# Attention at 1250 nodes: the value products of a head pair in one piece every second step, not in halves every step

### What is the reference?

```python
scores = jnp.einsum('bhqd,bhkd->bhqk', q, k) / jnp.sqrt(jnp.float32(D_K))
attn = jax.nn.softmax(scores, axis=-1)
out = jnp.einsum('bhqk,bhkd->bhqd', attn, v)
out = out.transpose(0, 2, 1, 3).reshape(B, S, D_MODEL)
return out @ wo
```

### What was edited?

`prob_v` loses its parameter for the half. It is now called only in the odd steps (1, 3, 5, 7), where it computes all ten key tiles of a pair; in the even steps there is none. The instructions are the same in number and shape, and the pair is complete at the end of the same odd step as before. Its waits stand in front of the whole, so they now count the copies of the steps before the odd step.

```diff
-            def prob_v(t, c, half, step_t, step_h):
-                if half == 0:
-                    for who, freed in (("act", tr_act), ("dve", tr_dve)):
-                        pe.wait_ge(freed, taken(step_t, who, place(step_t, step_h, 0)))
-                    if c == 0 and not first(t):
-                        pe.wait_ge(a_norm, t)
-                for k in range(TILES // 2 * half, TILES // 2 * (half + 1)):
+            def prob_v(t, c, step_t, step_h):
+                for who, freed in (("act", tr_act), ("dve", tr_dve)):
+                    pe.wait_ge(freed, taken(step_t, who, place(step_t, step_h, 0)))
+                if c == 0 and not first(t):
+                    pe.wait_ge(a_norm, t)
+                for k in range(TILES):
                     for i in range(2):
                         h = 2 * c + i
                         last = mm(psPV[DHEAD * i:DHEAD * (i + 1), c, :], vals[:, k, DHEAD * h:DHEAD * (h + 1)],
                                   probT[h % 4][:, k, :], start=k == 0, stop=k == TILES - 1)
-                if half == 1:
-                    last.then_inc(a_pv, 1)
+                last.then_inc(a_pv, 1)
...
-                if h < 4 and not first(t):
-                    prob_v(t - 1, (h + 4) // 2, h % 2, t, h)
-                elif h >= 4 and not drain(t):
-                    prob_v(t, (h - 4) // 2, h % 2, t, h)
+                if h in (1, 3) and not first(t):
+                    prob_v(t - 1, (h + 4) // 2, t, h)
+                elif h in (5, 7) and not drain(t):
+                    prob_v(t, (h - 4) // 2, t, h)
```

### What does the profiler show before the change?

One profiled execution on the slowest core, in us unless ns is written; L12 is line 12 of the kernel. 1 busy time (PEld: TensorE's weight loads), 2 busy tenths in 40 slices (PEclk: granted clock), 3 DMA queues, 4 the chain that ended last, 5 costly groups with the idle time before them and its releaser, 6 DMA issues.

```text
span 1062.5 us, 21685 instructions
## 1 busy us (share of the span) xinstructions
PE 983.2 (93%) x7404; PEld 706.4 (66%) x7404; DVE 667.8 (63%) x1956; ACT 451.7 (43%) x1033; POOL 203.7 (19%) x347
## 2 busy tenths in 40 slices
PE   2999998989999999888999599998999999999997
PEld 2555566656677667678787355547787777877775
DVE  8799553399999999970222444307666666656553
ACT  4444511134555555552212233316555544654552
POOL 2111000144666666662000000000000000000000
PEclk9999999999999999998999899999999999999999
DMA  5600100000000000400000053100000000000000
GB/s 142 160 1 2 39 22 1 11 11 12 11 10 10 10 10 10 152 4 2 1 2 1 2 150 79 35 0 1 11 0 10 10 10 3 6 10 10 10 0 20
DMA packets 23399, 26.29 MB, mean 25 GB/s; under 512 B 7746, under 2 KB 14146, under 8 KB 23340
## 3 DMA queue, kind: packets, MB, share of 16 engines
q1 hardware_dynamic: 23340, 25.48, 8.7%
HBM read 19.06 MB, written 2.56 MB: 20 GB/s over the span
## 4 chain that ended last, share of the span: by engine, by line
PE 60%; DVE 24%; issue 6%; ACT 4%; DMA 3%; POOL 1%; DVEq 1%; SPq 1%; ACTq 0%; POOLq 0%
PE ps L1718 11%; PE ps L2011 7%; PE ps L1928 6%; PE ps L1996 6%; DVE i L1336 5%; PE ps L1725 4%; PE ps L1738 4%; PE ps L1971 4%; DVE work L1366 4%; DVE v L1334 4%; PE ps L1623 3%; PE ps L1972 3%; DVE z L1364 3%; PE ps L1612 3%; DVE nmax L1505 3%
## 5 line engine op out<-in xcount | busy, mean ns | idle before, releaser
L1045 ACT ACTIVATE adj<-ps,nmax 125x226 f32<-125x226 f32 (+3 forms) x160 | 123.5, 777 | 143.1 <-DVE nmax L1505 74.0
L1505 DVE TENSOR_REDUCE nmax<-ps 125x1 f32<-125x1250 f32 x80 | 115.7, 1446 | 35.2 <-PE ps L1972 34.3
L1996 PEld LDWEIGHTS ps<-ident,adj 125*125 125x125 f32 x800 | 118.3, 187 | 17.3 <-DVE wC L1521 0.5
L1996 PE MATMUL ps<-ident,adj 125*125 125x125 f32 x800 | 128.1, 274 | 0.7 <-DVE wC L1521 0.3
L1718 PE MATMUL ps<-wD,colB 128*125 128x512 f32 x200 | 91.2, 598 | 6.1 <-ACT regB L1060 4.4
L769 POOL COPY adj<-rinv 125x512 f32<-125x512 f32 x10 | 6.1, 613 | 443.3 <-DVE rinv L1543 443.3
L1971 PE MATMUL ps<-adj,regA 128*125 128x512 f16 (+2 forms) x240 | 85.9, 358 | 3.0 <-ACT adj L1045 2.9
L1972 PE MATMUL ps<-adj,regA 128*125 128x512 f16 (+2 forms) x240 | 81.1, 338 | 0.0
L1718 PEld LDWEIGHTS ps<-wD,colB 128*125 128x125 f32 x200 | 36.1, 187 | 49.3 <-issue 43.2
L1336 DVE FIND_INDEX8 i<-v,work 125x8 uint32<-125x256 f32 x160 | 64.0, 420 | 0.0
L1334 DVE MAX8 v<-work 125x8 f32<-125x256 f32 x160 | 55.3, 412 | 10.6 <-ACT work L887 10.6
(11 more groups left out here) (256 smaller groups left out, 2089.5 us busy)
## 6 DMA issues: line engine op xcount, KB each, us to landing
xres<-in_x SPq DMA_DIRECT2D x10, 250.0 KB
out_x<-adj SPq DMA_DIRECT2D x10, 250.0 KB
regA<-in_x SPq DMA_DIRECT2D x1, 2000.0 KB
adj<-adj SPq DMA_DIRECT2D x8, 208.5 KB, 4.1
wA<-in_Wl0T SPq DMA_DIRECT2D x1, 1024.0 KB, 12.7
wB<-in_Wr0T SPq DMA_DIRECT2D x1, 1024.0 KB, 5.5
wC<-in_Wl1T SPq DMA_DIRECT2D x1, 1024.0 KB, 22.4
wD<-in_Wr1T SPq DMA_DIRECT2D x1, 1024.0 KB, 18.7
```

Of the source, the lines that this page charges most:

```text
L1045: nc.scalar.activation(probs[h % 2][:, lo:hi], psScore(h % 2)[:, lo:hi], ACT.Exp, bias=nmax[0:ROWS, h:h + 1], accum_out=psum_p[0:ROWS, i, ...
L1505: nc.vector.tensor_reduce(nmax[0:ROWS, h:h + 1], psScore(h % 2), X, ALU.max, negate=True).then_inc(a_max, 1)
L1996: last = tr(psTP[bank][:, ROWS * (k - lo):ROWS * (k - lo + 1)], probs[h % 2][:, ROWS * k:ROWS * (k + 1)], idr)
```

### What were the times without the change?

| | before |
|---|---|
| median of 3 runs | 1065.87 us (1064.33 to 1066.55) |
| the profiled execution's own time | 1064.7 us |
| its span | 1062.5 us |
| granted TensorE clock over the span | 0.987 |
| TensorE busy (matmuls) | 983.2 us, 93% |
| VectorE busy | 667.8 us, 63% |
| ScalarE busy | 451.7 us, 43% |
| stretch 735 to 1025 us (attention, 290 us): TensorE / VectorE / ScalarE busy | 281.54 / 182.77 / 151.97 us |

### Faster or slower?

The edit cost 1.9% of the run time.

The changed kernel takes 1085.48 us (median of 4 runs, 1082.54 to 1087.84) against 1065.1 us in the runs of before: slower by 1.9%, ratio 1.0188 with a 95% interval of 1.0159 to 1.0218.

The account below looks back on a forecast made before the run. TensorE was taken to bound the attention, but only just, its third score part waiting for the chain. Nine tiles at +1.85 us (16.7), the first tile 1.2 and the drain up to 1 made 19 us: 1085 us, range 1073 to 1098.

Parts of the forecast that it names:

- Slack: Step 6 to 7: the chain frees the third score part after 3.05 us; TensorE came to it 0.5 us later.
- the gain in front of the wait: Step 6 to 7: 1.35 us leave the even step, but TensorE must wait for the chain, so only 0.45 us is gained.
- The price of the second half: Odd step: it takes over the half product and pays 1.05 us; step 6 to 7 then loses 0.6 us.
- the 0.3 us assumed: Pair of even and odd step: without waits, one product in one piece would save 0.3 us.
- The output product: Step 4 to 5: it starts behind a ScalarE copy that follows the same chain, so nothing is gained: +1.05 us.
- The extra turn: Step 2 to 3: it covers the chain and its own wait shrinks: about -0.5 us.
- The sum: Whole attention: +1.85 us a tile; nine tiles 16.7, first tile's two boundaries 1.2, drain up to 1: 19 us.
- The other side: Third score part not held, the chain running earlier: 38 pairs save 0.3 us each, 1055 us; chance of faster 0.06.

### Why was the prediction right?

**The main cause.** A tile of 125 queries takes eight steps, one for each head. TensorE computes the scores of each head in three column parts, and the third part of one head must wait until VectorE has taken the row maximum of the head before and ScalarE its first exponential. Moving half of the value products out of the even steps made TensorE come to the third part of the odd steps before that chain had freed it. In the changed kernel that part starts 3.08 us after the third part of the step before, with 0.66 us of recorded idle time ended by ScalarE; the chain, up to ScalarE's read behind that exponential, ends at 3.02 us. With the maximum cut from 1.45 to 0.42 us (taken over 256 of the 1250 scores) the whole products ran 4.15 us faster than the halves (1055.41 against 1059.56 us) instead of 20 us slower. So the cost was this chain, with what hangs on it, and not the product in one piece.

**Slack was read from one step, and it held.** The forecast took the chain as 3.05 us and TensorE's own time from third part to third part as 3.53, so 0.5 us to spare, and said that the change takes 1.35 us out in front of the wait and puts 1.05 behind it. The chain's times, 936.90 and 939.93, are 3.03 us apart and not 3.05; the third part starts 0.06 us behind the chain's end, where the forecast's 3.05 leaves 0.02. With its own times (940.43 less 939.95) the gain in front of the wait would have been 0.48 us and not the 0.45 that it wrote, so that 0.45 also came out is partly luck. The sizes are small against the 0.5 us of slack, and the mechanism stands. Between steps 6 and 7 the first score of the odd step came 1.32 us sooner (1.79 to 0.47), the third part only 0.45 (3.53 to 3.08). Between steps 0 and 1, where VectorE's sum of the exponentials stands in the chain too, it came 0.36 sooner (3.54 to 3.18). Moving just 0.42 us, with three key tiles in the even step and seven in the odd in place of five and five, changed the pair of steps 6 and 7 by 0.02 us: below the slack, the move was free.

**The price of the second half was a little small.** This is the part of the product that the odd step takes over. Forecast at 1.05 us a pair, it measured 1.13 (3.57 to 4.70 from third part to third part). Where nothing was held, with the short maximum, the odd step took 4.65; the remaining 0.05 came only where the third part starts right behind the chain: there the transposes start 0.30 us behind the third part (954.58 to 954.88) and not 0.24. The four pairs cost 2.04 us a tile, 0.19 more than the forecast 1.85, and 0.14 of that is in the two pairs where this price is met in full (0.76 for 0.7, 0.68 for 0.6). The real profit of joining two halves is smaller too: 0.19 us a pair between plain steps, with the short maximum (3.53 + 3.57 to 2.26 + 4.65), and not the 0.3 us assumed.

**The output product.** In step 5 TensorE also multiplies the tile before by the output weights. The forecast said that nothing is gained in front of this product since it starts behind a ScalarE copy on the same chain. It starts 4.60 us behind step 4's third part with halves, 4.59 with whole products, 4.59 with a split of three and seven, and 3.57 with the short maximum and whole products. The pair of steps around it cost 1.07 us, the most of the four.

**The extra turn.** Step 2 has a fourth group of transposes, for the reciprocal sums. The forecast gave its pair -0.5 us since these fill the time and their own wait shrinks; -0.47 came. With only this pair whole the kernel ran at 0.9972 of before, 2.3 us faster, with 0.29 us saved a tile. The other 0.18 came only together with the whole product of step 1, behind which ScalarE reaches step 2 earlier (wait 0.27 in place of 0.51 us). And the turn only just covers the chain: in the changed kernel the third part of step 3 starts 0.05 us behind the chain's end, as in the held steps, with no idle time recorded.

**The sum.** Eight tiles of the loop gave 16.6 us together; the first tile 1.5 (24.93 to 26.40), the last tile's steps 0.9 and what follows them 1.4: 20.4 us in the traces, and the medians differ by 20.4. The forecast had 19: 16.7 for nine tiles (17.5 came, the last one giving only half a tile's loss), 1.2 for the first and up to 1 behind them. So every term was a little small but for the last loop tile's.

**The other side.** The forecast's warning was that the third part might not be held, as the chain could run earlier behind the longer odd step; that would have given 1055 us. The chain didn't run earlier, 3.02 us after against 3.03 before. The case needs it shorter by about 0.8 us (3.08 held against 2.26 unheld); with the maximum 1.03 us shorter the whole products indeed beat the halves.

A rule that speaks for the change is in the Trainium skill, "Perfetto Trace Analysis", section "Matmul Optimizations": matmuls should run back to back in batches, as TensorE's power follows its use. In this case the granted clock was 1.00 over the attention in both traces, so longer batches had nothing to win from it. The same page, section "Optimizing Scalar/DVE Operations", says that where these engines aren't saturated but cause bubbles on others, breaking up instructions may help. The trace agrees with its premise (in the changed kernel VectorE was busy 204.81 of 345 us of the attention, yet its one 1.45 us maximum held TensorE); splitting it wasn't tried, only shortening it.

### What carries over to other kernels?

In a software pipeline, work placed after a step isn't filler: it is the time that the other engines' chain has to finish. Before moving a block from one step to another, measure for each wait behind it how long after the chain the engine arrives; here a move below that slack was free, and what was moved above it was lost on one side and paid in full on the other. Join blocks where something else covers the chain (here the step with the extra turn), and leave them split elsewhere.

### What was unexpected of the hardware?

Joining two blocks saves little more than one short gap. In the kernel before, TensorE stands idle for 0.17 us between a value product and the next score, with no wait recorded:

```profile
938.69 0.13 PEld L1971 LDWEIGHTS ps<-adj,regA 128*125 x1 [0.17 <-issue]
```

With nothing held (the short maximum), the even step shrank by 1.27 us (3.53 to 2.26) and the odd one grew by 1.08 (3.57 to 4.65), where ten more passes at 0.105 us are 1.05. The profit, 0.19 us a pair, is about that one gap. A wait in front of a score part also costs a little more than its idle time: 0.06 us until the next transposes.
